# First group's queries and keys written in two pieces, tile 0 apart from the rest

## The diff under test

For group 0, the four copies of the queries are each made in two: first the 4 blocks (128 columns) of tile 0, for all four lane masks, then the 12 blocks (384 columns) of tiles 1 to 3. The masked keys are likewise written in two operations, 4 blocks and 12. The pieces for tile 0 signal semaphores of their own, and tile 0's scores wait for these; tile 1's scores now wait for the rest. Groups 1 to 3 are as before (their keys are written by ScalarE).

```diff
+                    x = bank(("q", g))[:, :].rearrange("p (b q) -> p b q", q=W)
+                    if g == 0:
+                        for a in range(NA):
+                            act.activation(qa[:, 0:BPT, a, :], x[:, 0:BPT, :], ACT.Copy, scale=first[:, H_AM + a:H_AM + a + 1]).then_inc(
+                                sem("qa_first"), 1)
+                    rest = slice(BPT if g == 0 else 0, GN // W)
                     for a in range(NA):
-                        act.activation(qa[:, :, a, :], bank(("q", g))[:, :].rearrange("p (b q) -> p b q", q=W), ACT.Copy,
+                        act.activation(qa[:, rest, a, :], x[:, rest, :], ACT.Copy,
                                        scale=first[:, H_AM + a:H_AM + a + 1]).then_inc(sem("qa_ready"), 1)
...
-                    shape = [P, 2, GN // W, W]
-                    dve.tensor_tensor(kc[:, :, 1:1 + GN // W, 1:1 + W],
-                                      bank(("k", g))[:, :].rearrange("p (b j) -> p b j", j=W).unsqueeze(1).to_broadcast(shape),
-                                      first[:, H_KM:H_KM + 2].unsqueeze(2).unsqueeze(3).to_broadcast(shape),
-                                      ALU.mult).then_inc(sem("kc_ready"), 2)
+                    x = bank(("k", g))[:, :].rearrange("p (b j) -> p b j", j=W)
+                    for lo, hi, name, by in ((0, BPT, "kc_first", 1), (BPT, GN // W, "kc_ready", 2)):
+                        shape = [P, 2, hi - lo, W]
+                        dve.tensor_tensor(kc[:, :, 1 + lo:1 + hi, 1:1 + W], x[:, lo:hi, :].unsqueeze(1).to_broadcast(shape),
+                                          first[:, H_KM:H_KM + 2].unsqueeze(2).unsqueeze(3).to_broadcast(shape),
+                                          ALU.mult).then_inc(sem(name), by)
...
-                if i == 0:
+                if t == 0:
+                    pe.wait_ge(sem("qa_first"), NA)
+                    pe.wait_ge(sem("kc_first"), 1)
+                elif i == 0 or t == 1:
                     pe.wait_ge(sem("qa_ready"), NA * (g + 1))
                     pe.wait_ge(sem("kc_ready"), 2 * (g + 1))
+                if i == 0:
                     pe.wait_ge(sem("k_front"), g + 1)
                     pe.wait_ge(sem("kc_gate"), 1)
```

## The program it belongs to

```python
Q = (x @ wq).reshape(Bx, Sx, N_HEADS, HEAD_DIM).transpose(0, 2, 1, 3)
K = (x @ wk).reshape(Bx, Sx, N_HEADS, HEAD_DIM).transpose(0, 2, 1, 3)
...
Qb = Q.reshape(Bx, H, nb, W, D)
Kp = jnp.pad(K, ((0, 0), (0, 0), (W, 0), (0, 0))).reshape(Bx, H, nb + 1, W, D)
Kw = jnp.concatenate([Kp[:, :, :-1], Kp[:, :, 1:]], axis=3)
...
sc = jnp.einsum('bhnid,bhnjd->bhnij', Qb, Kw) / np.sqrt(D).astype(np.float32)
sc = jnp.where(mask[None, None], sc, -jnp.inf)
p = jax.nn.softmax(sc, axis=-1)
```

## The kernel as it stood

| | before |
|---|---|
| median of 3 runs | 198.63 us |
| profiled execution | 199.35 us |
| its span in the trace | 197.6 us |
| PE busy | 176.5 us (89%) |
| ACT busy | 159.0 us (80%) |
| DVE busy | 153.3 us (78%) |
| POOL busy | 138.3 us (70%) |

### One profiled run, no edit

One profiled execution on the slowest core, in us unless ns is written; L12 is line 12 of the kernel. 1 busy time (PEld: TensorE's weight loads), 2 busy tenths in 40 slices (PEclk: granted clock), 3 DMA queues, 4 the chain that ended last, 5 costly groups with the idle time before them and its releaser, 6 DMA issues.

```text
span 197.6 us, 5150 instructions
## 1 busy us (share of the span) xinstructions
PE 176.5 (89%) x1826; PEld 141.1 (71%) x1826; DVE 153.3 (78%) x442; ACT 159.0 (80%) x310; POOL 138.3 (70%) x127
## 2 busy tenths in 40 slices
PE   8889998689897999999999999989999979999930
PEld 3457675554576978679989988868778868799820
DVE  2569988999899979989788986888821669866771
ACT  3698797876877989897889998899997589999520
POOL 2069889898799998996878988969999731200211
PEclk9999999999999999999999999999999999999985
DMA  6990501000000010000000000030000000000131
GB/s 203 340 316 3 162 2 41 20 0 0 3 2 5 0 56 0 5 2 3 0 3 0 5 0 0 3 80 5 0 0 0 5 27 0 3 0 4 51 85 32
DMA packets 6299, 7.24 MB, mean 37 GB/s; under 512 B 640, under 2 KB 5120, under 8 KB 6016
## 3 DMA queue, kind: packets, MB, share of 16 engines
q1 hardware_dynamic: 6272, 6.88, 11.0%
HBM read 5.83 MB, written 1.05 MB: 35 GB/s over the span
## 4 chain that ended last, share of the span: by engine, by line
PE 67%; ACT 13%; issue 8%; DVE 7%; POOL 1%; POOLq 0%; DVEq 0%; ACTq 0%
PE ring L1252 20%; PE ring L1256 11%; PE ring L1268 7%; PE scores_ps L1142 7%; PE ring L1115 4%; PE lscores_ps L1171 4%; PE side L1206 3%; PE side L1220 3%; ACT gqa L661 2%; ACT qa L628 2%; PE ring L1325 2%; PE ring L1101 1%; PE side L1231 1%; PE side L1238 1%; ACT L709 1%
## 5 line engine op out<-in xcount | busy, mean ns | idle before, releaser
L1252 PE MATMUL ring<-h_hi,w_hi 128*128 128x256 f32 (+1 forms) x216 | 45.2, 330 | 1.1 <-ACT h_hi L727 1.1
L560 POOL TENSOR_TENSOR h_lo<-hf,h_hi 128x512 fp32r<-128x512 f32 x32 | 40.6, 1289 | 1.6 <-ACT h_hi L727 1.6
L576 POOL TENSOR_TENSOR prT<-pT,cst 128x1024 f32<-128x1024 f32 x16 | 37.9, 2374 | 0.4 <-DVE pT L937 0.4
L547 POOL TENSOR_TENSOR rs<-ve,negh 128x1 f32<-128x1 f32 (+2 forms) x22 | 14.1, 646 | 33.3 <-DVE ve L1035 23.5
L1252 PEld LDWEIGHTS ring<-h_hi,w_hi 128*128 128x128 f32 x216 | 32.3, 189 | 4.9 <-ACT h_hi L727 1.5
L1256 PE MATMUL ring<-h_lo,w_hi 128*128 128x256 f32 (+1 forms) x162 | 34.7, 321 | 0.0
L749 ACT ACTIVATE hf<-ring,sc 128x256 f32<-128x256 f32 (+1 forms) x48 | 24.3, 545 | 9.0 <-PE ring L1268 8.6
L727 ACT ACTIVATE h_hi<-hf 128x512 fp32r<-128x512 f32 x48 | 29.8, 629 | 1.2 <-DVE hf L999 0.6
L1256 PEld LDWEIGHTS ring<-h_lo,w_hi 128*128 128x128 f32 x162 | 25.6, 188 | 2.8 <-DVE h_lo L1007 0.4
L584 POOL TENSOR_TENSOR pr<-pr,fac 128x512 f32<-128x512 f32 x16 | 16.8, 1049 | 6.1 <-DVE fac L915 6.0
L1142 PE MATMUL scores_ps<-kc,qa 64*128 64x128 f32 x256 | 18.6, 283 | 1.8 <-ACT th L681 1.1
(11 more groups left out here) (118 smaller groups left out, 418.4 us busy)
## 6 DMA issues: line engine op xcount, KB each, us to landing
hf<-ffn_w SPq DMA_DIRECT2D x2, 1024.0 KB, 8.4
xr<-x_rows SPq DMA_DIRECT2D x4, 256.0 KB, 3.7
hf<-ffn_w SPq DMA_DIRECT2D x1, 512.0 KB, 4.0
xT<-x_cols SPq DMA_DIRECT2D x2, 256.0 KB, 5.2
out<-fin SPq DMA_DIRECT2D x4, 128.0 KB, 2.4
out<-fin SPq DMA_DIRECT2D x2, 256.0 KB, 3.0
first<-head SPq DMA_DIRECT2D x1, 388.0 KB, 3.1
first<-head SPq DMA_DIRECT2D x1, 320.0 KB, 3.5
```

What stands on the lines that cost most here:

```text
L560: pool.tensor_tensor(h_lo[stage][:, c, x], hf[stage][:, c, x], h_hi[stage][:, c, x].bitcast(F32), ALU.subtract).then_inc(sem(f"lo{stage}_r ...
L576: pool.tensor_tensor(prT[t % 2][:, :, :, :, :].rearrange("p c b h q -> p (c b) h q"), pT[t % 2][:, :, :, :].rearrange("p c b q -> p (c b) ...
L1252: pe.matmul(o, w_hi[w][:, c], hi[k], start=(start and k == 0), stop=False, skip_group_check=True)
```

## A guess before measuring

The prediction took ScalarE to bound the first stage: four more copy starts add 0.7 us, of which about 0.6 us stays, so 198.63 + 0.6 = 199.2 us, between 198.5 and 200.0.

## Measured

Run time went up by 1.9%.

| | before | after |
|---|---|---|
| median | 198.72 us (4 runs, 198.59 to 202.63) | 202.76 us (4 runs, 201.72 to 203.62) |
| profiled execution | 199.35 us | 203.62 us |
| its span in the trace | 197.6 us | 201.8 us |
| PE busy | 176.5 us (89%) | 180.5 us (89%) |
| ACT busy | 159.0 us | 159.6 us |

The ratio is 1.0193, with an interval of 1.0144 to 1.0241: slower, by 2.9 to 4.8 us; the medians differ by 4.04 us.

What follows compares the result with a forecast made beforehand.

Steps and rivals of the forecast that it cites:

- ScalarE bounds this stage: First stage: ScalarE has no idle time noted from 6.65 us to the first exponential at 13.89 and tanh at 14.38.
- four more starts of a copy cost 0.7 us: ScalarE's query copies, eight for four: the columns stay the same, each added start costs about 0.17 us, together 0.7 us.
- about 0.6 us of it is left at the end: End of the kernel: about 0.6 of the 0.7 us added on ScalarE's queue remains, giving 199.2 us.
- the first exponential can't use the earlier scores: First stage: ScalarE arrives last at the first exponential with its queue unchanged, so tile 0's sooner scores bring nothing there.
- TensorE's running ahead: First stage, a way to no slowdown: earlier scores let TensorE run ahead, leaving 198.5 us or a little less.
- the forecast 0.8: Tile 0's mask products on TensorE: they could begin near 8.35 us instead of 9.18, some 0.8 us sooner.
- the chain behind is packed: From tile 1's scores at 14.63 us on, the chain is packed with TensorE work, where little is won back.

## Review

### Why the prediction was wrong

The forecast was 199.2 us, 0.6 us more than before; the kernel took 202.76 us, 4.04 more. The main cause of the slowdown is TensorE's clock: in the profiled run, 3.71 of the 4.02 us of delay came in two stretches at half clock, 2.19 us near 13 to 20 us and 1.52 near 68. The other three runs have mean clocks of 0.963 to 0.972, beside 0.983 in the profile of the kernel before.

The runs put the first fall down to idle time that the change made. Tile 0's scores, made 1.16 us earlier, let TensorE run ahead while the added copies held ScalarE back, and TensorE then stood idle for 0.65 us ahead of tile 0's latent scores, where the kernel before has no idle time. Call this the second gap; the first is the 0.69 us behind tile 0's scores, and the third, ahead of tile 1's scores, is in the kernel before too. With the split copies kept and tile 0's scores held back, the median was 199.61 us. With the early scores kept and just the second gap filled with three idle products, it was 199.83 (the kernel before beside it: 199.45); with the same products in the first gap alone it was 201.74, in the third alone 202.72. In the kernel before, idle products in its two gaps brought no gain (200.24 beside 199.33). Over all kernels, 15 of 21 runs with the second gap open took more than 201 us, and 7 of 33 with it closed.

- That ScalarE bounds this stage, so that the early scores gain nothing: held. ScalarE had no idle time noted between its copies and the first exponential, and the exponential came at 14.26 us, was 13.89, though the scores were ready sooner.
- That four more starts of a copy cost 0.7 us: close. From the first copy to the next operation it took 2.87 us (6.46 to 9.33) where it had taken 2.30 (6.65 to 8.95): 0.57 us more. Tile 1's scores came only 0.36 us later, as ScalarE began 0.19 us earlier in this run.
- That about 0.6 us of it is left at the end: held where the clock held. Two profiled runs of the changed kernel with one gap filled, the second and the first, kept full clock to 190 us and started their last residual sum 0.35 and 0.73 us later than the kernel before. With the split copies but the scores as late as before, the ratio was 1.002 (0.9975 to 1.0065).
- That the first exponential can't use the earlier scores, and that these were therefore free: this is the step that failed. The forecast counted what an earlier start could bring, put its cost at nothing, and knew TensorE's running ahead only as a possible gain, to 198.5 us. The early start came, 1.16 us for the forecast 0.8, and moved idle time on TensorE: in the changed kernel it is idle for 0.69 us from 9.38 and for 0.65 us from 11.75 us, where the kernel before has 0.84 us up to 9.18 and 0.80 us up to 14.63. The granted clock fell from 1.00 to 0.50 at about 12.84 us and came back at about 19.66; tile 1's scores took 2.08 us for 1.16, and 2.19 us were lost in this stretch alone. No term of the sum was at half clock. That the kernel came out slower, as forecast, owes more to luck than to the reason given: most of the loss is a term that the forecast did not have.
- That the chain behind is packed, so that little is won back: true, and it worked against the forecast, as 2.19 us lost on TensorE were still 2.47 us of delay, with the 0.36 us before them, at 66.65 us.

On the levels, the Trainium skill's page "TensorE: Matmul & The Clock Gate" (Part 1, What's actually happening) has two of them, half and full, with activity as what releases the lower one; the traces agree, at 0.50 and 1.00. The same part says that how many products run slow at a kernel's start differs from run to run of one kernel. The traces agree in kind: the nine idle products with which every kernel here begins took 4.02 us in the changed kernel, and 3.50 us in the kernel with all three gaps filled. In the middle of a kernel, too, runs differ: with the third gap filled, five took 198.35 to 200.48 us and seven 202.66 to 204.99.

What stays open: where the clock fell in the runs that were not profiled is not known, so it is argued from the counts that the slow runs with the second gap open fell there. Of the profiled runs with it open, the changed kernel fell there, and the two with the first or the third gap filled, both quick ones, did not; with the scores late and the gap closed, one profiled run fell early all the same, behind an idle time of 1.66 us. That the second gap acts together with a neighbour is argued too, as filling the first and third together, the second left open, was not tried. The 1.52 us near 68 us came behind a 1.32 us gap that the kernel before has too, and such later falls came in other kernels as well (near 38 and 66 us with all three early gaps filled), so the change can't be shown to cause them. Of the kernel before no run above 201 us was profiled, so where its clock falls is unknown.

### What to carry to other kernels

Work that is made ready earlier on an engine that then waits for the same late partner as before does not shorten anything; it only moves that engine's idle time. On TensorE, ask where the idle time goes: here a new short gap most likely cost more than the work that moved, and cheap idle products in that gap were the test and, in most runs, the cure, though they brought the kernel back only to the time of the one before. When a kernel's times spread, look at the granted clock of each run and compare many runs before a difference of 2% is believed.

### What the runs showed of the hardware

- The length of a single idle time did not decide whether the clock fell. In the changed kernel's trace no gap of TensorE between 8 and 12.84 us was longer than 0.69 us, and the clock fell to 0.50; with the first gap filled, gaps of 0.65 and 0.79 us passed at 1.00. One of 1.32 us passed at 1.00 in the kernel before, and in the changed kernel the clock fell to 0.50 behind the same gap, at about 67.4 us.
- TensorE's busy time does not show a half clock. From 15 to 20 us it was busy 5.00 of 5 us in the changed kernel and 4.99 in the kernel before, at a granted clock of 0.53 and 1.00. The Trainium skill, "Trainium Kernel Development and Optimization" (Performance Expectations), calls busy time of matmuls a bad measure of distance from the best, for another reason, their pipelining; here too it misleads, with 89% of the span busy before and after.
- One kernel's spread, which goes with the clock, is as large as the effect: the kernel before ran from 197.22 to 201.95 us on one chip, with mean clocks of 0.993 and 0.961 in its fastest and slowest run.
